# Eight raw chunks and three places for their halves, in place of six and four, in a graph layer with routed experts on one core

## The chip, the core and the metric

The kernel runs on one core of a Trainium2 chip. The metric is the time of one launch on the device in microseconds. The engines are TensorE (PE, matmuls; PEld is its weight loads), VectorE (DVE), ScalarE (ACT), GpSimd (POOL) and SyncE (SP), which here only starts transfers.

## What is computed

```python
def _L0_gnn_ref(X, A_hat, w, W_agg):          # X, 8192 x 128; A_hat, 8192 x 8192
    agg = jnp.matmul(jnp.matmul(A_hat, X), W_agg)
    agg = jax.nn.relu(agg)
    s = jax.nn.sigmoid(w)[:, None]
    return s * agg + (1.0 - s) * X

def _L0_ffn_ref(x, W1, b1, Wg, bg, Wd, bd):   # 128 -> 512, 8 experts 512 -> 128
    xf = x.reshape(-1, orig_shape[-1])
    H = jax.nn.gelu(xf @ W1 + b1, approximate=False)
    probs = jax.nn.softmax((H @ Wg + bg) / TEMP, axis=-1)
    assign = jnp.argmax(probs, axis=-1)
    out = jnp.zeros_like(xf)
    for e in range(Wd.shape[0]):
        y = H @ Wd[e] + bd[e]
        sel = (assign == e)[:, None]
        out = out + jnp.where(sel, probs[:, e:e + 1] * y, 0.0)
    return out.reshape(orig_shape)

x = x + _L0_gnn_ref(_layernorm(x, axis=-1), adj, L0_gnn_w, L0_gnn_W_agg)
x = x + _L0_ffn_ref(_layernorm(x, axis=-1)[None], L0_ffn_W1, ...)[0]
```

All data is float32. The adjacency matrix, 268 MB, is read once.

## The kernel before, in words

The 8192 rows of the result are worked on in 16 blocks of 512. The sum over the 8192 columns of a block is cut into 32 chunks of 256 columns (JB = 2 times 128), each a transfer of 512 KB into one of RAW = 6 places of `raw`. One step of the program, a tick t, belongs to one chunk; block b owns the chunks 32b to 32b+31.

The first 32 ticks (block 0, the first stage) multiply raw chunks as they are, while x is loaded, normalized and split into `xw_hi` and `xw_lo`. From tick 32 on (the second stage) each chunk is split: ScalarE copies it to `a_hi` in a shorter format (L502), VectorE subtracts that from the raw chunk to give `a_lo` (L593), and TensorE makes six matmuls from the two (L822) that add up in `agg`. `a_hi` and `a_lo` have RING = 4 places. The waits around them are:

- SyncE asks for chunk t when VectorE has done the low half of chunk t - RAW (`load`, L344).
- ScalarE splits chunk t when it has landed and when TensorE has done the products of chunk t - RING (`split`, `act.wait_ge(adj_mm, t - RING + 1)`).
- VectorE follows ScalarE's half, TensorE follows VectorE's half.

Every engine runs a list in fixed order. A loop over ticks writes it: first the work on chunk t, then whatever else is due at that tick. That other work is placed by the constants at the head of the file (PE_Z, ACT_AGG, DVE_X1 and so on), which count ticks from the end of a block's chunks. For block b, with its products complete at the end of tick 32(b+1)-1, and counting on into the next block's chunks:

- ScalarE copies `agg` to `agg_t` behind the split of tick 3 (L543; for block 0 behind tick 1). TensorE multiplies it with W_agg behind the products of tick 1 (L870, "z"). ScalarE applies relu behind the splits of ticks 4 and 5 (L552).
- VectorE adds the skip path and takes statistics at tick 6 (L727, L731), aggregates at 7 (L736), and normalizes at ticks 10 and 11 (L742).
- TensorE transposes at tick 14 (L847). It makes the four products of layer 1 (L857) at ticks 19, 20, 24 and 25, the logits at 28 (L892), and turns them at 31 (L901). ScalarE's gelus of those four (L565) are behind the splits of ticks 23, 24, 28 and 29, and its copy of the logits is at 32 (L571). At ticks 28 and 29 ScalarE also computes the skip path (L515).
- Routing on VectorE is at ticks 34 to 41, for all blocks but the last 10 later, so at ticks 12 to 19 of the block after (L751 to L782). GpSimd then stores each row with an index into a table of records, ordered by expert.

Groups of 4 tiles of 128 records are read back and go through layer 1 once more and their expert's product (L847, L857, L585, L936). Three of 18 groups start within the chunks, at START = 436, 498 and 506; the others follow when all chunks are done. A group's layer 1 is at ticks 5, 6, 10 and 11 behind its start, its gelus at 9, 10, 14 and 15.

Layer 1 alternates between two banks, hb0 and hb1, for blocks and groups together, in the order of ticks. So a product of layer 1 waits until the gelu of the product two before it has emptied the bank (`pe.wait_ge(hid_act, n - 1)`). Behind the last chunk the room of `raw` holds records.

AHEAD says how many groups of x are loaded ahead of the chunks in the first stage.

Of the kernel before, what the change touches and what calls it, by code (L numbers as in the profile page):

```python
# [22 lines left out]
JB = 2  # L23
CHUNKS = TILES // JB
TICKS = BLOCKS * CHUNKS
RAW = 6
RING = 4
HC = HID // P
UNITS = BLOCKS
CPU = TPB // JB  # L30
XNB = 4
XB = 6
AHEAD = RAW // CPU
WARM = 13
EPS = 1e-5
REC = 2 * C + 8
# [114 lines left out]
def build(nc, x, adj, w, W_agg, W1, b1, Wg, bg, Wd, bd, ident, rank, lower, starts, tiles, rowid, out):  # L151
    with ExitStack() as ctx:
        def sb(name, shape, dt=F32):
            return ctx.enter_context(nc.sbuf_tensor(name, shape, dt))
# [4 lines left out]
        def sem(name):  # L159
            return ctx.enter_context(nc.semaphore(name))  # L160
# [27 lines left out]

        raw = sb("raw", [P, RAW, JB, BLOCK])
        a_hi = sb("a_hi", [P, RING, JB, BLOCK], F32R)  # L190
        a_lo = sb("a_lo", [P, RING, JB, BLOCK], F32R)
        xb = sb("xb", [P, 2, TPB, C])
# [51 lines left out]
        for _ in range(5):  # L244
# [3 lines left out]
                raw_flat[:, o:o + GT * C].rearrange("p (k c) -> p k c", c=C), xb[:, 0]]  # L248
        assert o + GT * C <= RAW * JB * BLOCK

# [33 lines left out]

        raw_in = [sem(f"raw_in{r}") for r in range(RAW)]
        adj_hi = sem("adj_hi")
# [57 lines left out]
        def _(sp):  # L344
            def load(t):
                old = t - RAW
                if 0 <= old < CHUNKS:
                    sp.wait_ge(adj_mm, old + 1)
                if old >= CHUNKS:
                    sp.wait_ge(adj_lo, old - CHUNKS + 1)  # L350
                nc.sync.dma_start(raw[:, t % RAW], adj[t // CHUNKS, t % CHUNKS]).then_inc(raw_in[t % RAW], 16)

            def load_x(n):
                if n >= XB:
                    sp.wait_ge(su_xn, (n - XB + 1) * 2)
                    sp.wait_ge(su_xn_pool, (n - XB + 1) * 2)
                nc.sync.dma_start(x_set[n % XB], x[:, n]).then_inc(x_in[n % XB], 16)
# [3 lines left out]
            for n in range(UNITS):  # L361
                while ahead < min(UNITS, 2 * n + 1 if n < AHEAD else n + AHEAD + 1):
                    load_x(ahead)
# [126 lines left out]
        def _(act):  # L490
# [6 lines left out]
            def split(t):  # L497

                act.wait_ge(raw_in[t % RAW], 16 * (t // RAW + 1))
                if t >= CHUNKS + RING:  # L500
                    act.wait_ge(adj_mm, t - RING + 1)
                nc.scalar.activation(a_hi[:, t % RING], raw[:, t % RAW], ACT.Copy).then_inc(adj_hi, 1)  # L502

# [85 lines left out]
        def _(dve):  # L589
            def split(t):  # L590

                dve.wait_ge(adj_hi, t - CHUNKS + 1)
                nc.vector.tensor_tensor(a_lo[:, t % RING], raw[:, t % RAW], a_hi[:, t % RING].bitcast(F32),  # L593
                                        ALU.subtract).then_inc(adj_lo, 1)
# [378 lines left out]
```

## Time and profile before

| | us |
|---|---|
| median of 3 runs | 1002.18 (1001.98 to 1005.54) |
| the profiled execution | 1002.21 |
| its span, first to last instruction | 1000.4 |
| TensorE busy in it | 960.1 |
| VectorE busy | 772.6 |
| ScalarE busy | 672.4 |
| GpSimd busy | 279.0 |

Chunks are loaded from 1.2 us on. The second stage runs from 66.0 us, its first split, to 865 us, and the remaining expert groups from there to the end. Matmuls are pipelined, so that each counts some 0.39 us while they start 0.23 us apart; busy time is the union. In the views, a group's idle time is that of the engine just before the group's instructions, with what ended it behind an arrow. A wait for several events is put down to the one that came last.

### The profile page before, as it was taken

The numbers are of one execution on the slowest core, as the hardware profiler recorded it, in microseconds if no ns is written. First come the engines' busy times: TensorE is split into PE (matmuls) and PEld (weight loads), VectorE is DVE, ScalarE is ACT, GpSimd is POOL, SyncE is SP. The second block draws the span as 40 slices with busy tenths as digits, with TensorE's granted clock in tenths as the row PEclk, the third lists the DMA queues.
The fourth block names the chain that finished last, engine by engine and source line by source line (L and its number), as shares of the span: only waits on it lengthen the run. The fifth ranks groups of instructions, "written<-read, shape, count | busy, mean of one in ns | idle before, by whom it ended". The sixth has DMA issues, their size and how long they took to land.

```text
span 1000.4 us, 14385 instructions
## 1 busy us (share of the span) xinstructions
PE 960.1 (96%) x4548; PEld 739.3 (74%) x4548; DVE 772.6 (77%) x1380; ACT 672.4 (67%) x846; POOL 279.0 (28%) x269
## 2 busy tenths in 40 slices
PE   7998999999999999999999999999999999998996
PEld 2446777777777777777777777776778777777996
DVE  5748788888888888979797979798968888465443
ACT  1237877777777777787878787876776777543442
POOL 7951012111212121212030302121122312056555
PEclk9999999999999999999999999999999999999999
DMA  9999989999989998999999999999997999344520
GB/s 349 363 353 378 358 310 366 317 368 314 365 315 359 327 352 315 371 317 349 337 346 346 338 348 332 357 328 315 323 358 267 324 323 374 113 122 146 149 64 27
DMA packets 97452, 304.68 MB, mean 305 GB/s; under 512 B 13410, under 2 KB 23906, under 8 KB 97378
## 3 DMA queue, kind: packets, MB, share of 16 engines
q1 hardware_dynamic: 89712, 287.54, 80.4%
q0 software_dynamic: 6224, 15.94, 4.2%
q8 instruction: 38, 0.62, 0.3%
q10 hardware_dynamic: 1442, 0.28, 0.1%
q14 instruction: 36, 0.29, 0.1%
HBM read 289.65 MB, written 14.52 MB: 304 GB/s over the span
## 4 chain that ended last, share of the span: by engine, by line
PE 63%; DVE 24%; ACT 4%; issue 4%; DMA 3%; ACTq 1%; DVEq 0%; SPq 0%; POOL 0%; POOLq 0%
PE agg L822 39%; DVE a_lo L593 15%; PE hb L857 9%; PE yb L936 5%; PE agg L837 5%; ACT a_hi L502 3%; DMA raw<-in_adj 2%; PE hb L892 2%; ACT rec L552 2%; DVE rec L742 1%; DVE st L731 1%; PE tb L870 1%; PE tb L847 1%; DVE rec L727 1%; DMA rows_i<-in_rowid 1%
## 5 line engine op out<-in xcount | busy, mean ns | idle before, releaser
L593 DVE TENSOR_TENSOR a_lo<-raw,a_hi 128x1024 fp32r<-128x1024 f32 x480 | 573.2, 1220 | 120.9 <-ACT a_hi L502 115.2
L502 ACT ACTIVATE a_hi<-raw 128x1024 fp32r<-128x1024 f32 x480 | 503.4, 1060 | 154.3 <-PE agg L822 81.4
L822 PE MATMUL agg<-a_hi,xw_hi 128*128 128x512 f32 x960 | 391.2, 407 | 17.8 <-DVE a_lo L593 15.8
L822 PE MATMUL agg<-a_hi,xw_lo 128*128 128x512 f32 x960 | 377.6, 393 | 0.0
L822 PE MATMUL agg<-a_lo,xw_hi 128*128 128x512 f32 x960 | 374.9, 390 | 0.0
L822 PEld LDWEIGHTS agg<-a_hi,xw_hi 128*128 128x128 f32 x960 | 180.5, 188 | 89.3 <-DVE a_lo L593 53.2
L822 PEld LDWEIGHTS agg<-a_hi,xw_lo 128*128 128x128 f32 x960 | 180.3, 188 | 41.4
L822 PEld LDWEIGHTS agg<-a_lo,xw_hi 128*128 128x128 f32 x960 | 180.7, 188 | 34.0
L476 POOL DMA_INDIRECT records<-rec,pos_b x64 | 101.7, 1590 | 229.2 <-DVE pos_b L782 214.6
L462 POOL TENSOR_TENSOR veps<-mv,eps 128x4 f32<-128x4 f32 x16 | 16.4, 1026 | 425.6 <-DVE mv L736 425.6
L585 ACT ACTIVATE eh<-hb,b1c 128x512 f32<-128x512 f32 x72 | 48.5, 686 | 58.0 <-PE hb L857 35.3
L936 PE MATMUL yb<-wd,eh 128*128 x568 | 74.2, 279 | 5.6 <-DVE xb L805 2.9
L936 PEld LDWEIGHTS yb<-wd,eh 128*128 128x128 f32 x568 | 70.8, 193 | 11.1 <-issue 8.4
L857 PE MATMUL hb<-xnt_hi,w_hi 128*128 128x512 f32 x136 | 58.9, 433 | 1.6 <-ACT h_f L565 1.5
L857 PE MATMUL hb<-xnt_hi,w_lo 128*128 128x512 f32 x136 | 53.8, 396 | 0.0
L857 PE MATMUL hb<-xnt_lo,w_hi 128*128 128x512 f32 x136 | 53.6, 394 | 0.0
L526 ACT ACTIVATE xnt_hi<-tb 128x512 fp32r<-128x512 f32 x34 | 20.2, 595 | 22.5 <-PE tb L847 22.4
L837 PE MATMUL agg<-raw,tmp 128*128 128x512 f32 x64 | 29.7, 619 | 3.8 <-DVE tmp L613 3.8
L565 ACT ACTIVATE h_f<-hb,b1c 128x512 f32<-128x512 f32 x48 | 32.1, 671 | 1.4 <-PE hb L857 1.4
L857 PEld LDWEIGHTS hb<-xnt_hi,w_hi 128*128 128x128 f32 x136 | 26.0, 191 | 8.1 <-issue 3.6
L805 DVE TENSOR_TENSOR xb<-yb,bdb 128x128 f32<-128x128 f32 x39 | 11.3, 290 | 26.7 <-PE yb L936 21.8
L552 ACT ACTIVATE rec<-tb,s 128x128 f32<-128x128 f32 x64 | 19.9, 366 | 17.0 <-PE tb L870 17.0
(140 smaller groups left out, 708.1 us busy)
## 6 DMA issues: line engine op xcount, KB each, us to landing
raw<-in_adj SPq DMA_DIRECT2D x512, 512.0 KB, 5.4
raw<-records SPq DMA_DIRECT2D x43, 132.0 KB, 2.1
xb<-in_x SPq DMA_DIRECT2D x22, 256.0 KB, 5.5
recs<-records SPq DMA_DIRECT2D x28, 132.0 KB, 2.3
recs<-in_x SPq DMA_DIRECT2D x10, 256.0 KB, 6.1
wd<-in_Wd POOLq DMA_DIRECT2D x4, 512.0 KB, 12.3
records<-zrec SPq DMA_DIRECT2D x8, 132.0 KB, 1.7
records<-rec,pos_b POOLq DMA_INDIRECT x64
```

What stands on the lines that cost most here:

```text
L476: nc.gpsimd.indirect_dma_start(table[:, :], bass.IndirectOffsetOnAxis(ap=pos_b[:, b % 2, k:k + 1], axis=0), rec[:, b % 2, k, :], None).the ...
L502: nc.scalar.activation(a_hi[:, t % RING], raw[:, t % RAW], ACT.Copy).then_inc(adj_hi, 1)
L526: nc.scalar.activation(xnt_hi[:, n % 2, :], tb[:], ACT.Copy).then_inc(xt_hi, 1)
L552: nc.scalar.activation(rec[:, b % 2, k, 0:C], tb[:, k * C:(k + 1) * C], ACT.Relu, scale=s[:, n:n + 1]).then_inc(tb_free if k == TPB - 1 el ...
L565: nc.scalar.activation(h_t[h], hb[n % 2][:], ACT.Gelu, bias=b1c[:, h:h + 1]).then_inc(hid_act, 1)
L585: nc.scalar.activation(eh[:, g % 2, h, :], hb[n % 2][:], ACT.Gelu, bias=b1c[:, h:h + 1]).then_inc(hid_act, 1)
L593: nc.vector.tensor_tensor(a_lo[:, t % RING], raw[:, t % RAW], a_hi[:, t % RING].bitcast(F32), ALU.subtract).then_inc(adj_lo, 1)
L822: mm = nc.tensor.matmul(agg[B % 2][:], wt[:, j, :], a[:, t % RING, q, :], start=(j == 0 and n == 0), stop=(j == TILES - 1 and n == 2))
L837: mm = nc.tensor.matmul(agg[0][:], xn_f[n % XNB][:, j % TPB * C:(j % TPB + 1) * C], raw[:, t % RAW, q, :], start=(j == 0), stop=(j == TILE ...
L857: mm = nc.tensor.matmul(hb[n % 2][:], wt[:, h * P:(h + 1) * P], a[:, slot, :], start=(m == 0), stop=(m == 2))
L892: mm = nc.tensor.matmul(hb[n % 2][h * QUAD:(h + 1) * QUAD, :], wg[:, h, :], src, start=True, stop=True, tile_position=(0, h * QUAD))
L936: mm = nc.tensor.matmul(yb[k % 2][:, 0:C], eh[:, g % 2, h, k * P:(k + 1) * P], wd[:, h, bass.ds(e, C)], start=(h == 0), stop=(h == HC - 1))
```

## The change

RAW goes from 6 to 8 and RING from 4 to 3. AHEAD was RAW // CPU = 3 and is now written as 3, as it would be 4 otherwise. The loads of chunks wait for the low half of eight chunks before, the splits for the products of three chunks before. Per partition, a raw chunk takes 4 KB and a place of the ring 8 KB.

```diff
-RAW = 6
-RING = 4
+RAW = 8
+RING = 3
 HC = HID // P
 UNITS = BLOCKS
 CPU = TPB // JB
 XNB = 4
 XB = 6
-AHEAD = RAW // CPU
+AHEAD = 3
```

No engine has an instruction more or less, or in another place. ScalarE's list at the start of the second stage, before, from the split of tick 33 (raw_in is the landing of a raw place, adj_mm the count of chunks that TensorE has done, tb_mm that of its small products):

```order
L502 ACTIVATE a_hi<-raw 128x1024 [waits raw_in3]
L543 COPY tmp<-agg 128x512 [waits adj_mm]
L502 ACTIVATE a_hi<-raw 128x1024 [waits raw_in4]
L502 ACTIVATE a_hi<-raw 128x1024 [waits raw_in5]
L502 ACTIVATE a_hi<-raw 128x1024 [waits adj_mm,raw_in0]
L552 ACTIVATE rec<-tb,s 128x128 [waits tb_mm]
```

The same place of ScalarE's list after:

```order
L502 ACTIVATE a_hi<-raw 128x1024 [waits raw_in1]
L543 COPY tmp<-agg 128x512 [waits adj_mm]
L502 ACTIVATE a_hi<-raw 128x1024 [waits raw_in2]
L502 ACTIVATE a_hi<-raw 128x1024 [waits adj_mm,raw_in3]
L502 ACTIVATE a_hi<-raw 128x1024 [waits adj_mm,raw_in4]
L552 ACTIVATE rec<-tb,s 128x128 [waits tb_mm]
```

The instructions are the same. The first split that has to wait for TensorE is that of tick 35, where it was that of tick 36, and the places of `raw` are numbered over eight.

## Rows read from the trace of the kernel before

**Rows 1.** Costliest groups: line, engine, operation, count | busy us, mean ns | idle before
```profile
L593 DVE TENSOR_TENSOR a_lo<-raw,a_hi 128x1024 fp32r<-128x1024 f32 x480 | 573.2, 1220 | 120.9 <-ACT a_hi L502 115.2
L502 ACT ACTIVATE a_hi<-raw 128x1024 fp32r<-128x1024 f32 x480 | 503.4, 1060 | 154.3 <-PE agg L822 81.4
```

**Rows 2.** Waits of the span: who waited for whom, us in total, times, longest
```profile
DVE a_lo L593 <- ACT a_hi L502: 115.2, 142, 4.3
ACT a_hi L502 <- PE agg L822: 81.4, 188, 1.5
ACT a_hi L502 <- DMA raw<-in_adj: 72.1, 135, 1.8
PEld agg L822 <- DVE a_lo L593: 53.2, 90, 1.8
```

**Rows 3.** Stretches: length, busy us (count) by engine, clock, DMA share, GB/s; one block
```profile
264.00:315.70 51.70, 50.97 (x236) 39.79 (x235) 44.05 (x65) 39.74 (x49) 10.41 (x8) 1.00 0.94 343
```

**Rows 4.** Chain that ended last, one block and pieces elsewhere: start us, us, what
```profile
68.39 10.83 DMA raw<-in_adj
...
239.48 3.38 DVE a_lo L593 x3
...
283.00 0.91 PE tb L870 x8
...
291.15 3.38 DVE a_lo L593 x3
...
301.80 1.65 PE agg L822 x6
...
322.03 4.12 PE agg L822 x18
...
729.93 7.94 DMA raw<-in_adj
```

**Rows 5.** Timeline of ScalarE, ticks 3 to 11: start us, us, what [idle before]
```profile
279.90 1.06 ACT L502 ACTIVATE a_hi<-raw 128x1024 fp32r<-128x1024 f32 x1 [0.31 <-PE agg L822]
280.86 0.57 ACT L543 COPY tmp<-agg 128x512 f32<-128x512 f32 x1
281.72 1.06 ACT L502 ACTIVATE a_hi<-raw 128x1024 fp32r<-128x1024 f32 x1 [0.29 <-PE agg L822]
...
284.45 1.06 ACT L502 ACTIVATE a_hi<-raw 128x1024 fp32r<-128x1024 f32 x1
...
285.89 2.02 ACT L502 ACTIVATE a_hi<-raw 128x1024 fp32r<-128x1024 f32 x2
...
292.69 1.06 ACT L502 ACTIVATE a_hi<-raw 128x1024 fp32r<-128x1024 f32 x1 [0.75 <-PE agg L822]
```

**Rows 6.** Timeline of TensorE's weight loads in the same block
```profile
282.61 1.10 PEld L870 LDWEIGHTS tb<-wagg,tmp 128*128 128x128 f32 x8
```

**Rows 7.** Timeline around ticks 441 and 442, ScalarE and TensorE
```profile
737.89 1.06 ACT L502 ACTIVATE a_hi<-raw 128x1024 fp32r<-128x1024 f32 x1 [0.62 <-DMA raw<-in_adj]
...
740.44 0.47 PE L857 MATMUL hb<-xnt_hi,w_hi 128*128 128x512 f32 x1 [1.53 <-ACT h_f L565]
...
742.64 0.19 PEld L857 LDWEIGHTS hb<-xnt_hi,w_hi 128*128 128x128 f32 x1 [0.32 <-ACT tmp L565]
```

**Rows 8.** Timeline around ticks 504 and 505, ScalarE and TensorE's weight loads
```profile
850.68 1.06 ACT L502 ACTIVATE a_hi<-raw 128x1024 fp32r<-128x1024 f32 x1 [0.28 <-PE agg L822]
...
850.88 0.19 PEld L857 LDWEIGHTS hb<-xnt_hi,w_hi 128*128 128x128 f32 x1
...
853.14 0.19 PEld L857 LDWEIGHTS hb<-xnt_hi,w_hi 128*128 128x128 f32 x1 [0.24 <-ACT h_f L565]
```

**Rows 9.** Waits between 66 and 80 us
```profile
ACT a_hi L502 <- DMA raw<-in_adj: 7.0, 5, 1.8
```

**Rows 10.** Stretches of the first stage and the start of the second, columns as above
```profile
20.00:50.00 30.00, 30.00 (x69) 13.20 (x68) 21.87 (x105) 6.18 (x10) 28.25 (x38) 0.97 0.98 365
...
68.00:80.00 12.00, 8.79 (x37) 6.05 (x37) 5.22 (x5) 5.98 (x8) 0.00 (x0) 1.00 1.03 415
```

## The prediction

> **What bounds the kernel now.** I first read the costliest groups [rows 1]: the two halves of each adjacency chunk are made by ScalarE (high half, 1.06 us) and VectorE (low half, 1.22 us), 480 times each. Then the waits [rows 2]. ScalarE's split waits 81.4 us for TensorE (188 times), which is the ring of halves being full, and 72.1 us for raw chunks to land (135 times). VectorE waits 115.2 us for ScalarE; TensorE's weight loads wait only 53.2 us for VectorE. So there are waits for both resources that the change trades, and the sums do not say which of them matter. The busy time of a typical block [rows 3] says who is near full: TensorE is busy 50.97 of 51.70 us, VectorE 44.05, ScalarE 39.74.
>
> The chain of waits through one such block [rows 4] decides. It runs in two pieces. From the z product at 283.00 it goes through ScalarE's relu and splits to VectorE at about 287, and stays on VectorE without a break until 301.80 (splits, layer norm, routing). Then it is on TensorE until the next block's z product, with 18 matmuls in 4.12 us, so 1.37 us for the six of a chunk. No raw transfer is on it. The pattern repeats block after block (the three splits at 239.48 come again at 291.15, 51.7 us later). In the whole run only two raw transfers stand in the chain, at 68.39 and 729.93, 10.83 and 7.94 us long.
>
> **What the change does to the ring.** No engine gets another instruction or another order. What moves is one wait: the split of chunk t needed the products of chunk t-4, and now needs those of t-3. The loop through one place is: split 1.06, low half 1.22 [rows 1], six matmuls that find TensorE empty 1.65 [rows 4], and hand-overs that I put at 0.2 in all (an estimate: it is what is left between the loop and the 4.12 us after which ring-bound splits follow three chunks): about 4.12 us. Four places allow 4 x 1.37 = 5.49 us of TensorE's time for it, three allow 3 x 1.37 = 4.12. The spare 1.37 us is gone exactly, and whatever stands on ScalarE or VectorE beside the splits must show, unless TensorE itself has other work in that loop.
>
> There is a handy rule for the new times. A split whose row says "<-PE agg" started at the moment the chunk four before it was done. Its predecessor will in future wait for that same moment. So where splits are bound by the ring, each moves to the old start of the next one. Three steps in a block [rows 5]:
>
> (1) The z product. The copy of agg to agg_t is written behind the third split of the block (tick 3), while TensorE wants it after its own tick 1. That split moves from 279.90 to 281.72. The copy follows 0.96 later and takes 0.57, so it ends at 283.25 and z can load its weights at about 283.3. It loaded them at 282.61 [rows 6]. That is 0.7; some 0.1 comes back, since six matmuls after a halt take 1.65 us and not 1.78 from their first weight load in full flow (1.37 plus the 0.4 by which loads run ahead). Cost 0.6.
>
> (2) Entry into VectorE's stretch. Chunk 0 of the block is done just before 281.72, so chunk 1 is at 283.09, and chunk 2, behind z (0.91, rows 4), at 285.37; with the 0.6 of step 1 at 285.98. The split of tick 5 waited for the relu until 284.45; now it waits for chunk 2, until 285.98. The two relus and the next split follow 1.44 later as before (284.45 to 285.89), at 287.42 for 285.89: VectorE's unbroken stretch begins 1.5 later. At its start TensorE waits for VectorE at once, so TensorE is 1.5 late, 0.9 more than by step 1.
>
> (3) Inside the stretch. The split of tick 10 moves to the old start of tick 11, 292.69, plus the 1.5: 294.2. VectorE can start on it at 295.3. By its own chain (291.15 plus two of three splits in 3.38, plus 1.5) it would be at 294.9. Another 0.4. At ticks 11 to 17 VectorE's extra work keeps it behind ScalarE, so nothing is added there; at tick 18 a last 0.1.
>
> Together 2.0 us for a block. From 301.80 on the chain is TensorE's, and at 4.12 against 4.12 the ring just feeds it; the gelus and skips of ScalarE fit in where layer 1 or the logits hold TensorE up. I charge nothing there. Blocks 2 to 15 have this pattern: 14 x 2.0 = **+28.0**. Block 1 has no late routing and its splits wait for transfers at first; only step 3 remains, **+0.5**.
>
> **Gelus behind the ring.** Where an expert group's layer 1 meets a block's, TensorE at tick T needs a bank that ScalarE frees with a gelu at tick T+3, four times in the run (ticks 441, 442, 504, 505). With four places the split ahead of that gelu needed chunk T-1, with three it needs chunk T itself. At 441 [rows 7] the split at 737.89 waited for a transfer, and TensorE went on at 740.44, 2.55 later, after 1.53 idle; less that and the three matmuls of the layer 1 product before it (half a chunk's 1.37), chunk 441 ended at 738.2, so the split goes to 738.3 and the cost is 0.4. At 442 the split moves behind chunk 442, done at about 742.7, and 2.5 later is 745.3 where TensorE went on at 742.64: 2.7. At 504 [rows 8] the split that frees the bank takes the slot at 850.68; 0.97 for it, 0.67 for the gelu and a hand-over end at 852.35 where TensorE was ready at 850.88: 1.5. At 505 TensorE went on at 853.14, 2.46 after the split; now that split waits for chunk 505 (about 853.4): 2.7. Together **+7.3**.
>
> **What eight raw chunks give.** A chunk may be requested two chunks earlier. In the blocks, transfers are not on the chain, so I take nothing. At the start of the second stage they are: the wait of splits for transfers between 66 and 80 us is 7.0 us [rows 9], while the 2 MB of Wd arrive too. Two more chunks could have landed by then, if the queues had room before: they moved 365 GB/s at 20 to 50 us and 415 at 68 to 80 [rows 10], so there was some. Two chunks of 0.52 MB at 415 GB/s are 2.5 us: **-2.5** (bounds 0, if there was no room, and -7.0, if all those waits were saved).
>
> The Trainium skill (DMA: Bandwidth & Descriptors, Specifications) gives a core about 358 GB/s from HBM. The 415 of [rows 10] is above that, so the trace decides against it here; by the page there was no room at 20 to 50 us, this term would be 0, and the sum 2.5 higher.
>
> The wait at 729.93 to 737.87 is taken over by the ring at tick 441, so nothing more is gained there. The first stage runs at TensorE's pace, the tail behind the last chunk does not use the ring: nothing for either.
>
> **Sum.** The profiled execution took 1002.21 us (span 1000.4 and 1.8 around it), the median is 1002.18. 1002.2 + 28.0 + 0.5 + 7.3 - 2.5 = 1035.5, say 1035.
>
> **Rivals.**
> A, half the cost. The ring only delays VectorE's entry, and the z product finds cover, or the late split of tick 5 is made up by TensorE's slack: steps 1 and 3 vanish, 0.9 for each of 14 blocks, and half of the gelus' 7.3. 1002.2 + 12.6 + 3.7 - 2.5 = 1016. For it: [rows 2] show 115.2 us in which VectorE waits for ScalarE, most of it harmless. Against: at steps 1 and 3 TensorE or VectorE has no idle time to cover anything.
> B, more than forecast. The stretch from 301.80 on is fed with nothing to spare. If the loop is 4.3 and not 4.12 us, each of some 15 chunks of a block without other TensorE work costs 0.06: 0.9 x 14 = 13, at 1048.
> C, the other side: faster. Transfers are late for ScalarE 135 times, 72.1 us [rows 2], and ScalarE's lateness is what VectorE waits for. If the raw ring is the short one, and the ring of halves has a place to spare, the transfers' share of the chain goes, 10.83 + 7.94 at most. That gives 983 to 1000, about 992. It decides from the point at which the loop through three places is under the 4.12 us that TensorE takes, extras included. Against: in [rows 4] no transfer is on the chain, and the extras are there.
> The Trainium skill (Perfetto Trace Analysis, Identifying Performance Opportunities) says that the same gap repeated on the engine that should be saturated can mean too few buffers. That is this rival if the buffers meant are the raw ones; the trace has the repeated gap, but in front of it stand VectorE and the halves.
> D, no change: both terms are hidden or cancel, 998 to 1006. That the room is not there is no rival: 6 x 4 + 4 x 8 and 8 x 4 + 3 x 8 KB per partition are both 56.
>
> **Chances.** Forecast (1026 to 1044) 0.62, A (1007 to 1026) 0.19, B (over 1044) 0.09, C 0.05, D 0.05. The range from 1012 to 1048 takes in the forecast and most of A and B. A measurement of this kernel can tell 0.5% from no change: faster by more 0.05, within 0.05, slower 0.90.
>
> **What would show it.** In the profile after: blocks 53.7 us apart for 51.7; the split behind which agg is copied starts when chunk 0 is done, and z waits for ScalarE's copy about 0.6 us in each block; the tick 5 split has TensorE's products as its releaser and no longer z; the waits of splits for TensorE rise well above 81.4 us and those for transfers fall well under 72.1; TensorE waits 2 to 3 us for gelus around ticks 442 and 505. If blocks stay at 51.7 us, the ring steps are wrong; if they stretch by 2 us with no wait of z for the copy, only step 1 is. If the splits from 68 us on still wait 7 us for transfers, the gain at the start is.

## The result and the profile after

| | before | after |
|---|---|---|
| median | 1002.08 us (4 runs, 1001.86 to 1005.54) | 1039.99 us (4 runs, 1039.13 to 1041.84) |
| the profiled execution | 1002.21 | 1040.30 |
| its span | 1000.4 | 1038.5 |

The ratio is 1.0367 (95% interval 1.0349 to 1.0386): slower by 3.7%, 38 us. The forecast was 1035 us.

The costliest groups of the profile after, for [rows 1]:

```profile
L593 DVE TENSOR_TENSOR a_lo<-raw,a_hi 128x1024 fp32r<-128x1024 f32 x480 | 578.4, 1220 | 155.5 <-ACT a_hi L502 153.3
L502 ACT ACTIVATE a_hi<-raw 128x1024 fp32r<-128x1024 f32 x480 | 506.9, 1060 | 226.3 <-PE agg L822 219.7
```

The instructions last as long as before. Only their idle time has grown. The waits of the whole span, for [rows 2]:

```profile
ACT a_hi L502 <- PE agg L822: 219.7, 368, 3.8
...
DVE a_lo L593 <- ACT a_hi L502: 153.3, 218, 5.5
PEld agg L822 <- DVE a_lo L593: 73.8, 144, 1.9
...
ACT a_hi L502 <- DMA raw<-in_adj: 6.6, 9, 1.5
```

Splits wait 6.6 us for transfers where they waited 72.1, and 219.7 us for TensorE where they waited 81.4. Neither sum is a price: a split that waits for both is put down to the one that came last. Nearer to a price are the 20.6 us by which TensorE's weight loads wait longer for the halves, and the waits further down that are not for the halves at all.

One block by busy time (length, busy us and count by engine, granted clock, DMA share, GB/s), for [rows 3]:

```profile
264.00:317.90 53.90, 51.99 (x236) 39.30 (x235) 44.46 (x65) 39.74 (x49) 10.66 (x7) 1.00 0.93 325
```

The same 236 matmuls now take 53.9 us. The chain that ended last through this block, for [rows 4]:

```profile
255.31 1.65 PE agg L822 x6
...
288.10 0.57 ACT tmp L543
...
288.72 1.16 PE tb L870 x8
...
292.84 1.07 ACT a_hi L502
...
296.67 1.14 DVE a_lo L593
...
297.85 1.67 PE agg L822 x6
...
299.60 1.07 ACT a_hi L502
...
300.69 1.23 DVE a_lo L593
...
309.18 1.65 PE agg L822 x6
...
329.51 4.12 PE agg L822 x18
```

Three things are new. The copy (L543) stands ahead of z in the chain. The stretch that VectorE held alone is broken at 297.85, where six matmuls, a split and a low half take its place: one full turn of the loop. And 255.31 to 309.18 is 53.87 us, where the pattern repeated after 51.7. The tail of the chain, 18 matmuls in 4.12 us, is as before.

ScalarE and TensorE at the start of the block, from the timeline, for [rows 5, 6]:

```profile
287.13 1.06 ACT L502 ACTIVATE a_hi<-raw 128x1024 fp32r<-128x1024 f32 x1 [0.76 <-PE agg L822]
288.10 0.56 ACT L543 COPY tmp<-agg 128x512 f32<-128x512 f32 x1
288.56 1.06 ACT L502 ACTIVATE a_hi<-raw 128x1024 fp32r<-128x1024 f32 x1
288.72 0.97 PEld L870 LDWEIGHTS tb<-wagg,tmp 128*128 128x128 f32 x8 [0.73 <-ACT tmp L543]
...
291.38 1.06 ACT L502 ACTIVATE a_hi<-raw 128x1024 fp32r<-128x1024 f32 x1 [0.84 <-PE agg L822]
```

z's weights wait 0.73 us for the copy, and the split of tick 5 has TensorE's products as its releaser instead of z.

The trace holds the moment at which TensorE reports each finished chunk. From these, the lengths of the blocks of 32 chunks in us (one profiled execution each):

| block | before | after | difference | forecast |
|---|---|---|---|---|
| first stage | 68.4 | 68.7 | +0.4 | 0 |
| 1 | 56.5 | 54.9 | -1.6 | -2.0 |
| 2 to 12, each | 51.7 (12: 54.7) | 53.9 (12: 57.0) | +2.2, together +24.5 | +2.0, together +22.0 |
| 13 | 56.1 | 64.8 | +8.6 | +5.1 |
| 14 | 56.0 | 57.7 | +1.7 | +2.0 |
| 15 | 57.0 | 61.5 | +4.5 | +6.2 |
| the tail | 135.0 | 135.0 | +0.1 | 0 |

Before rounding, the differences add up to 38.1 us, as the two spans do; the forecasts add up to 33.3. Of blocks 2 to 11, nine take 53.8 or 53.9 us and one 54.1. The stalls in block 13, from the timeline of TensorE, for [rows 7]:

```profile
766.18 0.47 PE L857 MATMUL hb<-xnt_hi,w_hi 128*128 128x512 f32 x1 [1.96 <-ACT h_f L565]
...
767.94 0.63 PE L822 MATMUL agg<-a_hi,xw_hi 128*128 128x512 f32 x1
768.37 0.63 PE L822 MATMUL agg<-a_lo,xw_hi 128*128 128x512 f32 x1
768.80 0.63 PE L822 MATMUL agg<-a_hi,xw_lo 128*128 128x512 f32 x1
771.98 0.80 PE L857 MATMUL hb<-xnt_hi,w_hi 128*128 128x512 f32 x1 [2.55 <-ACT tmp L565]
```

The waits for the two gelus are there. But the matmuls between them start 0.43 us apart instead of 0.23. The stretch around them (length, busy us by engine, granted clock, DMA share, GB/s):

```profile
767.00:777.40 10.40, 7.85 (x20) 5.66 (x19) 1.25 (x2) 4.09 (x7) 0.00 (x0) 0.51 0.37 134
```

TensorE's granted clock was at its lower level, 1.2 GHz, for 10.2 us, from 767.3 to 777.5 us. So it fell 1.1 us after the end of the first wait, and the second wait lies inside the slow stretch. Before, no block shows that. In block 15 the waits came without it, for [rows 8]:

```profile
886.30 0.19 PEld L857 LDWEIGHTS hb<-xnt_hi,w_hi 128*128 128x128 f32 x1 [1.53 <-ACT eh L585]
...
891.19 0.19 PEld L857 LDWEIGHTS hb<-xnt_hi,w_hi 128*128 128x128 f32 x1 [2.98 <-ACT h_f L565]
```

One more wait is new, in block 1. From the timelines of ScalarE and of TensorE's weight loads:

```profile
105.39 1.28 ACT L565 ACT_TABLE_LOAD   x1
...
109.63 0.19 PEld L822 LDWEIGHTS agg<-a_hi,xw_hi 128*128 128x128 f32 x1 [1.04 <-DVE a_lo L593]
```

Ahead of the first gelu of the run ScalarE loads a table, once in each kernel, for 1.28 us. Before, TensorE did not wait behind it. After, the splits are less far ahead, TensorE waits here, and this adds 0.89 us to the delay at the 25th chunk of block 1.

### The profile page after: what moved, and what is told of

It is laid out like the page before. It is cut to its first block, busy times and chain, and to the rows that moved or that the text cites. A ratio compares the mean times of both kernels' runs of the same rounds, so it can differ in the third digit from the quotient of the medians.

```text
span 1038.5 us, 14386 instructions
## 1 busy us (share of the span) xinstructions
PE 977.4 (94%) x4548; PEld 733.6 (71%) x4548; DVE 777.8 (75%) x1380; ACT 672.9 (65%) x846; POOL 286.6 (28%) x269
## 4 chain that ended last, share of the span: by engine, by line
PE 65%; DVE 19%; ACT 8%; issue 5%; DMA 2%; ACTq 1%; DVEq 0%; POOL 0%; POOLq 0%
PE agg L822 42%; DVE a_lo L593 11%; PE hb L857 8%; ACT a_hi L502 5%; PE yb L936 5%; PE agg L837 5%; PE tb L870 2%; PE hb L892 2%; DVE rec L742 1%; DVE st L731 1%; PE tb L847 1%; DVE rec L727 1%; DMA raw<-in_adj 1%; DMA rows_i<-in_rowid 1%; ACT tmp L543 1%
## 5 line engine op out<-in xcount | busy, mean ns | idle before, releaser
L502 ACT ACTIVATE a_hi<-raw 128x1024 fp32r<-128x1024 f32 x480 | 506.9, 1060 | 226.3 <-PE agg L822 219.7
L822 PE MATMUL agg<-a_hi,xw_hi 128*128 128x512 f32 x960 | 396.1, 413 | 27.8 <-DVE a_lo L593 27.7
L822 PEld LDWEIGHTS agg<-a_hi,xw_hi 128*128 128x128 f32 x960 | 181.1, 189 | 118.7 <-DVE a_lo L593 73.8
L585 ACT ACTIVATE eh<-hb,b1c 128x512 f32<-128x512 f32 x72 | 48.5, 686 | 57.6 <-PE hb L857 33.3
L936 PEld LDWEIGHTS yb<-wd,eh 128*128 128x128 f32 x568 | 70.2, 192 | 12.6 <-issue 9.9
L857 PE MATMUL hb<-xnt_lo,w_hi 128*128 128x512 f32 x136 | 53.6, 394 | 0.0
L837 PE MATMUL agg<-raw,h_f 128*128 128x512 f32 x64 | 28.5, 596 | 1.4 <-DVE h_f L613 1.4
L857 PEld LDWEIGHTS hb<-xnt_hi,w_lo 128*128 128x128 f32 x136 | 25.7, 189 | 5.8
```

The source lines that it names most:

```text
L585: nc.scalar.activation(eh[:, g % 2, h, :], hb[n % 2][:], ACT.Gelu, bias=b1c[:, h:h + 1]).then_inc(hid_act, 1)
L822: mm = nc.tensor.matmul(agg[B % 2][:], wt[:, j, :], a[:, t % RING, q, :], start=(j == 0 and n == 0), stop=(j == TILES - 1 and n == 2))
L837: mm = nc.tensor.matmul(agg[0][:], xn_f[n % XNB][:, j % TPB * C:(j % TPB + 1) * C], raw[:, t % RAW, q, :], start=(j == 0), stop=(j == TILE ...
L857: mm = nc.tensor.matmul(hb[n % 2][:], wt[:, h * P:(h + 1) * P], a[:, slot, :], start=(m == 0), stop=(m == 2))
L936: mm = nc.tensor.matmul(yb[k % 2][:, 0:C], eh[:, g % 2, h, k * P:(k + 1) * P], wd[:, h, bass.ds(e, C)], start=(h == 0), stop=(h == HC - 1))
```

## The experiments

**Theory.** The time is lost because ScalarE's split, with all that stands behind it in ScalarE's list, is tied to a chunk that TensorE finishes later. It is lost at named places: z's wait for the copy (0.6 us a block), the late entry of VectorE (0.8), one turn of the loop at ticks 10 to 12 (0.45), the logits' wait for the fourth gelu (0.11), and four waits for gelus in blocks 13 and 15. **Rival one:** the loop through three places sets the pace by its length, and moving single steps is of no use. **Rival two:** it is the amount of room for the halves that counts, whichever half. **Rival three:** the raw chunks do more, or less, than help at the start.

**Six raw chunks with three places.** This undoes one half of the change.

```diff
-RAW = 8
+RAW = 6
 RING = 3
```

> Three places for the halves, but six raw chunks as before: the ring's part alone. My theory: the raw chunks only help at the start of the second stage, by the 3.0 us that are left there of the 4.5 gained, and not in the blocks, so 1043 us, with blocks 2 to 11 as long as with eight (53.87 us). If two more raw chunks gave nothing, 1040. If eight raw chunks cover part of the shorter ring in every block, blocks would be longer than 53.9 us and the time over 1047.

Measured: 1042.41 us (1042.34 to 1045.59), 1.0398 of before (1.0368 to 1.0428). Blocks 2 to 11 take 53.9 to 54.1 us, as with eight. So raw chunks do nothing inside the blocks, and the ring alone costs all of the 2.2 us. The medians alone could not say what the raw chunks give, as the interval overlaps that of the changed kernel (1.0349 to 1.0386); the blocks can. Block 1 takes 58.2 us and not 54.9, behind first stages of equal length (68.8 and 68.7): that is the gain at the start, 3.3 us. It also says what three places cost in block 1, 58.2 for 56.5. Between 66 and 80 us the splits wait 6.7 us for transfers, as before (7.0), where the profile after has this:

```profile
ACT a_hi L502 <- DMA raw<-in_adj: 3.1, 3, 1.2
```

Over the whole run the splits of this kernel, with six raw chunks, wait this long for transfers:

```profile
ACT a_hi L502 <- DMA raw<-in_adj: 11.3, 12, 1.5
```

So of the 65 us of such waits that went with the change, 61 went with the shorter ring, which makes the splits wait for TensorE in their place, and only 5 with the raw chunks.

Block 15 takes 63.2 us and not 61.5, and the reason is one I had missed. Here TensorE waits for the records of the second expert group (waits of the stretch 868 to 886 us):

```profile
PEld tb L847 <- DMA recs<-records: 1.9, 1, 1.9
```

The kernel before has the same wait, 1.8 us; the one with eight raw chunks has none. SyncE asks for records in one list with the chunks, so when chunks are asked for earlier, so are the records. In this rival three holds: more raw chunks do help at one place behind the start. Block 13 takes 61.3 us and not 64.8: the two waits for gelus are there to the same 1.95 and 2.55 us, and the clock stayed at 1.00 from 767.0 to 777.4.

**The copy one tick earlier.**

```diff
-ACT_AGG = 3
+ACT_AGG = 2
```

> Three places and eight raw chunks, with the copy of agg to agg_t written behind the split of tick 2 and no longer of tick 3. My theory: z's wait for the copy, 0.6 us in each of 14 blocks, goes, and the rest of the ring's cost stays: 1031.5 us, blocks of 53.3 us. If z's wait is only a symptom and the loop through the ring sets the pace, nothing changes: 1040.

Measured: 1033.23 us (1029.20 to 1034.44), 1.030 of before (1.0274 to 1.0327), 1.7 above what was expected. The profiled execution was the fastest of the four. Blocks 2 to 11 take 53.3 us for 53.9, as expected (one takes 53.6 for 54.1). In its chain, z follows TensorE's products again, and the loop at ticks 7 to 10 stays:

```profile
281.95 1.83 PE agg L822 x8
283.78 0.89 PE tb L870 x8
...
292.63 1.67 PE agg L822 x6
...
294.38 1.07 ACT a_hi L502
...
295.48 1.23 DVE a_lo L593
```

Rival one falls here: a step of 0.57 us moved by one tick, with the loop untouched, gives back 0.6 us in each block.

**The gelus one tick earlier.**

```diff
-ACT_G = (23, 24, 28, 29, 32)
+ACT_G = (22, 23, 27, 28, 32)
-EX_G = (9, 10, 14, 15)
+EX_G = (8, 9, 14, 15)
```

> Three places and eight raw chunks, with the gelus of a block's four layer 1 products behind the splits of ticks 22, 23, 27 and 28 (one earlier) and the first two of an expert group one tick earlier. My theory: the waits for a bank at ticks 441, 442, 504 and 505 go (6.6 + 4.1 us, with them the stretch in which TensorE's granted clock was 0.5), and the 0.11 us by which the logits wait for the fourth gelu in each block: 1040 - 10.7 - 1.5 = 1028. If the halved clock comes from something else than TensorE's idling there, 3.5 us of it stay: 1031.5.

Measured: 1026.39 us (1026.12 to 1026.71), 1.0229 (1.0204 to 1.0254). Block 13 takes 56.4 us for 64.8 and block 15 takes 57.3 for 61.5, together 12.6 less, with the 0.1 of each block in it. No lowered clock is left in the blocks. Blocks 2 to 11 are each about 0.1 us shorter, the 0.1 of the logits. The time fell 1.4 us more than the 12.2 expected. The kernel before already waits 1.53 us for a gelu at tick 441 [rows 7], and this move was not made with four places; so not all that it gives need be a loss of the change.

**Both.** The two edits above in one kernel.

> Both moves in one kernel: the copy at tick 2 and the gelus one tick earlier, with three places and eight raw chunks. My theory: the terms add up, 1040 - 8.5 - 12.2 = 1019 us, and what is left over the kernel before is the late entry of VectorE (0.9) and the split of tick 10 and later (0.55) in each block. If the loop through the ring is what binds, this ends at 1028 or above.

Measured: 1016.84 us (1016.08 to 1017.81), 1.0134 (1.0108 to 1.0160). Blocks 2 to 11 take 53.2 us, so 1.5 above before. By the medians, the moves of the copy and the gelus gave 6.8 and 13.6 us alone and 23.2 together. By the spans of the profiled executions it is 11.1, 14.1 and 23.5, a little less together than in sum, as both shorten block 13 (62.3, 56.4 and 55.8 us for 64.8). The copy's median is the one out of line: its four runs spread over 5.2 us, and the two longest had the lowest mean granted clock. What is left over the profile before is 14.6 us: blocks 2 to 12 add 17.3 and block 14 adds 1.0, block 1 gives back 2.5, and blocks 13 and 15, the first stage and the tail 1.1 together.

**Six raw chunks, four high places, three low ones.** Here the two halves get rings of their own. The wait for the chunk three before stands on VectorE, that of ScalarE is for four before.

```diff
+RH = 4
+RL = 3
...
-                if t >= CHUNKS + RING:
-                    act.wait_ge(adj_mm, t - RING + 1)
+                if t >= CHUNKS + RH:
+                    act.wait_ge(adj_mm, t - RH + 1)
...
                 dve.wait_ge(adj_hi, t - CHUNKS + 1)
+                if RL < RH and t >= CHUNKS + RL:
+                    dve.wait_ge(adj_mm, t - RL + 1)
```

> Six raw chunks, four places for high halves, three for low halves only: the wait for chunk t-3 now stands on VectorE and no longer on ScalarE. My theory: what costs is that ScalarE's split is in the loop. The loop through three low places is 1.22 + 1.65 + 0.15 = 3.0 us against 4.12, so there are 1.1 us to spare and the time stays at 1002. If it is the number of places as such, it would be near the changed kernel, 1036 or more.

Measured: 1003.16 us (1002.23 to 1004.40) beside 1003.73 for before, ratio 1.000 (0.999 to 1.0011). It is free, though VectorE now waits for TensorE and the sum looks like a cost (in this kernel L503 is the split, L596 the low half and L825 the products):

```profile
ACT a_hi L503 <- DMA raw<-in_adj: 85.9, 142, 2.1
ACT a_hi L503 <- PE agg L825: 71.0, 164, 1.5
DVE a_lo L596 <- ACT a_hi L503: 67.0, 81, 6.4
PEld agg L825 <- DVE a_lo L596: 48.4, 84, 1.8
DVE a_lo L596 <- PE agg L825: 44.2, 68, 2.6
```

VectorE waits 44.2 us for places, and TensorE's loads wait for VectorE even a little less than in [rows 2]. A place of the low half is held for 3.0 us of work (low half 1.22, six matmuls 1.65, hand-overs), and three of them last for 4.12.

**The mirror, with seven raw chunks: three high places, four low ones.**

```diff
-RAW = 6
-RH = 4
-RL = 3
+RAW = 7
+RH = 3
+RL = 4
```

> The mirror: seven raw chunks, three places for high halves and four for low ones. My theory: ScalarE's wait for chunk t-3 is all of the ring's cost, so the blocks are as long as in the changed kernel (53.87 us), and the time is 1040 plus half of the raw chunks' gain, 1041.5. If both halves carry part of the cost, it ends between 1010 and 1030.

Measured: 1041.63 us (1040.41 to 1043.57), 1.0389 (1.0367 to 1.0412). Blocks 2 to 11 take 53.9 to 54.1 us, as with three of both, and the ratio's interval overlaps that of the changed kernel. With the run above, rival two falls: all of the ring's cost comes with the high half's places.

**Eight raw chunks, four high places, two low ones.**

```diff
-RAW = 6
+RAW = 8
 RH = 4
-RL = 3
+RL = 2
```

> Eight raw chunks, four high and two low places: the low ring taken one place further, past the point where its loop of 3.03 us is longer than two chunks of TensorE (2.75). My theory: every chunk without other TensorE work takes 1.51 and not 1.37 us, and VectorE's extra work of a block (6 us) shows nearly in full where 1.7 us did: some 8 us a block, 1080 to 1130 us. If the low places do not matter at all, 999.

Measured: 1051.79 us (1049.71 to 1052.82), 1.0486 (1.0463 to 1.0510). Slower, past the point, but by 48 us and not by 80 or more. Blocks take 55.5 to 56.0 us, 4 more than before and not 8. The loop's excess came as expected: where TensorE has no other work, the reports of finished chunks alternate between 1.38 and 1.67 us, which is 3.05 for two chunks against 2.75, and the eight steps of 0.3 in a block make 2.4 us. What was too high was VectorE's extra work. Ticks 7, 11 and 12 add 0.8, 0.3 and 0.2, hardly more than with three high places, where nearly all of 6 us had been expected. That the rest is covered by the time in which VectorE waits for its own place anyway is likely, but not shown. Its waits:

```profile
DVE a_lo L596 <- PE agg L825: 149.7, 276, 1.7
PEld agg L825 <- DVE a_lo L596: 121.1, 252, 1.9
```

**Seven raw chunks, four high places, three low ones.** The free place of the low half given to the raw chunks, in the same 56 KB.

```diff
-RAW = 6
+RAW = 7
 RH = 4
 RL = 3
```

> The room that one low place leaves, given to a seventh raw chunk (7, 4 high, 3 low: the same 56 KB). My theory: no cost in the blocks, and half of what two raw chunks gave at the start of the second stage, 1.5 us, and about 1 us where a transfer stood in the chain near 730 us: 999.5. If only the start counts, 1000.5. If low places count as high ones, 1038.

Measured: 997.62 us (996.73 to 999.10), 0.9946 (0.9931 to 0.9961). This is faster than both kernels. Block 1 takes 55.7 us (56.6 with six), block 13 takes 54.5 (56.3), block 15 takes 55.4 (56.4), the others 51.7 as before. So with four high places a single raw chunk is worth some 3.8 us in these three blocks, more than the 2.5 I expected; the wait for records, 0.4 us with six raw chunks and none here, is a small part of it. The medians differ by more, 5.5 us: the profiled execution is the slowest of this kernel's six. The splits' waits for transfers fall from 85.9 us:

```profile
ACT a_hi L503 <- DMA raw<-in_adj: 8.4, 12, 1.6
```

**The first expert group at tick 440.** The kernel above, with one number of START changed.

```diff
-START = [436, 498, 506, 516, 531, 539, 547, 555, 563,
+START = [440, 498, 506, 516, 531, 539, 547, 555, 563,
```

> The kernel with 7 raw chunks, 4 high and 3 low places, and the first expert group started at tick 440 instead of 436, so that none of its layer 1 products needs a bank that a gelu three ticks later frees. My theory: the wait for that gelu at tick 441 goes, of which some 0.5 us is left with seven raw chunks (block 13 takes 54.5 us there), so 997 us or up to 1.5 below the kernel with START 436. If the group only collides with other work at its new place, it is slower, by up to 2 us.

Measured: 996.23 us (993.98 to 997.98), 0.9922 (0.9905 to 0.9938). The best of all, 0.8% below before. In its profile block 13 takes 53.5 us, where the one with START at 436 has 54.5. That the whole is faster by the 1.4 us between the medians isn't shown: the ranges of the two overlap.

## Why the prediction held, and which of its terms were off

**What bounds the kernel.** That the chain was to be read rather than the sums of waits held. Of the waits for transfers 65 us went, most of them by the shorter ring, and the raw chunks gave about 5 us of time; ScalarE's waits for TensorE grew by 138 us, and the time by 38.

**Step 1, the z product.** Forecast 0.6 a block. The finished chunk of tick 2 comes 0.59 later than before (these and the next figures are from block 5 of the two profiles), and moving the copy gives 0.6 back.

**Step 2, the entry into VectorE's stretch.** Forecast 0.9. Tick 7 adds 0.82. It was not undone by itself; the blocks of 53.2 us in the kernel with both moves keep it.

**Step 3, inside the stretch.** Forecast 0.4 and 0.1. Ticks 11 and 12 add 0.24 and 0.21, tick 19 adds 0.09.

**The rest of the block.** I charged nothing for the stretch on TensorE. The logits wait 0.11 us for the gelu behind the split of tick 29, and small delays add up to about 0.1 more. That is the step that was too low: 2.2 for 2.0, 2.5 us over blocks 2 to 12. The loop did feed TensorE, so rival B did not come. But "gone exactly" was not read from a row: the 0.2 for the hand-overs was what was missing to 4.12, so the loop had to come out at 4.12. In the chain of the profile after, six matmuls, split and low half take 4.07 us, from 297.85 to 301.92, and TensorE follows a low half by 0.04 (296.67 and 1.14, then 297.85), so 4.11 in all. That this is just under 4.12, and not the 4.3 of rival B, was luck.

**Block 1.** Forecast 0.5 for the ring, since only step 3 would remain. With six raw chunks in both kernels it is 1.7: 0.45 at ticks 11 and 12 as forecast, but also 0.35 at tick 19, 0.89 behind the table load, which I had not looked for, and 0.11 for the logits.

**The gelus behind the ring.** At ticks 504 and 505 the forecast was 1.5 and 2.7; the finished chunks come 1.38 and 2.76 later. At 441 and 442 it was 0.4 and 2.7; with six raw chunks, where the clock stayed up, the two cost 0.4 and 2.7. In the profile after, it was 6.6 for 3.1, by the lowered clock. I had priced a stall by its length alone, and did not think of what TensorE's clock does with it.

**The raw chunks.** At the start, forecast -2.5, measured -3.3 against six raw chunks. Against before, the changed kernel had gained 4.6 us by tick 37 and gave 1.6 back by tick 48, of it 0.4 to step 3, and 1.4 more to the end of block 1. What was missed is the records' transfer: 1.8 us at tick 498 went. Its wait stood in the profile before, and I had put it into the tail of the program without looking at its time. That in the blocks more raw chunks give nothing was right. For the room in the queues ahead of it, the profile after has this, from 20 to 50 us:

```profile
20.00:50.00 30.00, 30.00 (x67) 13.12 (x66) 21.86 (x106) 6.19 (x10) 28.25 (x38) 0.95 1.03 404
```

There was room: 404 GB/s for 365 in [rows 10]. The Trainium skill (HBM Reference, Specifications (TRN2)) says that 358 GB/s is the share of a core when its neighbour streams too and that a core alone reaches about 425; the trace of this one core, with its 404, agrees with that. In the prediction the share stood as a limit, by which nothing would be gained at the start; the 3.3 us measured there speak against it.

**The rivals.** A, half the cost: no step had the cover that it needed. C, faster: the gap repeated in front of TensorE did not shrink with two more raw chunks (75.2 us of waits of the weight loads with six and three places, 73.8 with eight). It grew when the high half lost a place, from 53.2. The Trainium skill (Perfetto Trace Analysis, Identifying Performance Opportunities) says that the same gap repeated on the engine that should be saturated can mean too few buffers; by these runs that is so for three high places. Whether a fifth would shorten the gap of the kernel before stays open: six raw chunks, five high and three low places would fill the same 56 KB, and were not run. Where a place of the low half was given up instead of a high one, the kernel became faster, as C has it, by 0.5%.

**What the errors add up to.** Blocks 2 to 12 +2.5, the clock +3.5, the ring in block 1 +1.2, the first stage +0.4, the raw chunks at the start -0.8, the records -1.8, and -0.2 elsewhere: 4.8 us between 33.3 and 38.1. The terms missed by more than their sum does, 7.6 us one way and 2.8 the other; that part of the agreement is chance.

## What to carry to other kernels

The depth of a ring is to be weighed against the loop that holds a place: from the first instruction that needs it free to the last that reads it, with every other instruction that stands in the same in-order list. Halves made by different engines have different loops, so they deserve rings of different depth; here four high and three low places cost nothing, and three high and four low ones cost 38 us, even with a raw chunk more. When a wait moves by one step, look for what else is queued behind it and who reads that, since moving a copy of 0.57 us and the gelus by one tick took back 23 of the 38 us. And where a transfer queue carries several kinds of loads, a deeper prefetch of one brings the others forward too.

## What was not expected of the hardware

TensorE's granted clock fell to 1.2 GHz in the blocks in some kernels and not in others, with nearly the same stalls. In block 13 of the profile after, TensorE idled 1.96 us up to 766.2, the clock fell at 767.3 for 10.2 us, and the second stall of 2.55 us lies in that stretch; in block 15, with two stalls again, it stayed up. The kernel with the copy one tick earlier has it low for 3.4 us in block 13 and again in block 15, the mirror for 3.4 us once, in block 13. With six raw chunks and three places, idle 1.95 and 2.55 us, it did not fall at all:

```profile
767.00:777.40 10.40, 5.90 (x25) 4.26 (x24) 3.14 (x3) 5.49 (x10) 0.00 (x0) 1.00 0.74 282
```

In none of the seven profiles without these pairs of stalls did it fall in a block. So it goes with the stalls, and what decides beyond them stays open. In the profile after it cost about 3.5 us: the two ticks took 6.6 us more than before, and 3.1 where the clock stayed up.

The first stage shows something like it. Each of the eleven profiles has a stretch at the lower clock between 7 and 25 us, 3.4 or 6.8 us long, and the first stage ended between 67.0 and 69.7 us; the three latest of those ends (69.7 us) are the three with 6.8 us. What is lost there is in part made up in block 1: the kernel with the gelus earlier ends its first stage 0.9 us later than the profile after, and its block 1 is 1.6 us shorter, of which the gelus' move explains 0.7. The kernel before, over all its runs, took from 1000.5 to 1006.3 us; no profile here divides that spread any further.
